# Building a graph's adjacency matrix from runs of 128 sorted edges per four destinations, with one-hots of 18 groups per comparison

## The edit

Groups become four destinations instead of 32, and a group's edges are one run of 128 consecutive edges. The edges are loaded as 1,326 overlapping rows of 128, one every 32 edges, 11 to a partition. VectorE finds, for all 630 groups at once, the last row that starts at an edge below the group (a product with ones sums the comparisons) and makes a one-hot of it over the rows; TensorE then picks the run's fields (source tile and destination, source in its tile, group) by products with these one-hots, so that each edge of a run lies in one partition and each group in one column. Each value is written twice side by side. One comparison then makes the one-hots of 18 groups, over two-byte pairs of an iota and of the doubled values, first 80 wide and then 128 wide. TensorE makes one product of 80 columns per group, six groups to a bank, and ScalarE stores a bank of 480 columns at a time. GpSimd has no part in the build any more. The padded number of destinations ND goes from 2,560 to 2,520.

```diff
-    G, CAP = 32, 6
-    UG = 4
-    NG = UG * (-(-N // (UG * G)))
-    BA = 3
+    G, GR = 4, 32
+    UG, SU = 6, 3
+    BG = UG * SU
+    NG = BG * (-(-N // (BG * G)))
+    NU = NG // UG
     ND = NG * G
-    COMB = NT * G
-    CB = COMB // 2
+    US = NT * G
     ET = -(-E // P)
-    EB = -(-ET // P)
     EL = E - (ET - 1) * P
-    ETP = ET + CAP + 1
+    ER = (E - P) // GR + 2
+    EB = -(-ER // P)
+    HG = NG // 2
...
+        onehot_u = build(2 * BG * US // 2).bitcast(FP16).rearrange("p (b g n) -> p b g n", b=2, g=BG)
+        onehot_a = build(2 * BG * P // 2).bitcast(FP16).rearrange("p (b g n) -> p b g n", b=2, g=BG)
...
-        FT = 13
+        ST, FT = 8, 12
...
-                full_b = (ET - 1) // P
-                sp.dma_start(raw_[:, 0:full_b, :], e[0:full_b * P * P].rearrange("(b p e) -> p b e", p=P, e=P)) \
+                rows = (EB - 1) * P
+                sp.dma_start(raw_[:, 0:EB - 1, :], bass.AP(e.tensor, e.offset, [[GR, P], [GR * P, EB - 1], [1, P]])) \
                     .then_inc(S["edges_loaded"], 16)
-                rest = ET - 1 - full_b * P
-                sp.dma_start(raw_[0:rest, full_b, :],
-                             e[full_b * P * P:(ET - 1) * P].rearrange("(p e) -> p e", e=P)) \
+                sp.dma_start(raw_[0:ER - 1 - rows, EB - 1, :],
+                             bass.AP(e.tensor, e.offset + rows * GR, [[GR, ER - 1 - rows], [1, P]])) \
                     .then_inc(S["edges_loaded"], 16)
-                sp.dma_start(raw_[rest:rest + 1, full_b, 0:EL],
-                             e[(ET - 1) * P:E].rearrange("(p e) -> p e", p=1)).then_inc(S["edges_loaded"], 16)
+                sp.dma_start(raw_[ER - 1 - rows:ER - rows, EB - 1, :],
+                             e[E - P:E].rearrange("(p e) -> p e", p=1)).then_inc(S["edges_loaded"], 16)
...
+            for n in range(NU):
+                act.wait_ge(S["counts_done"], n + 1)
+                nc.scalar.copy(AT[:, :, n * UG * G:(n + 1) * UG * G].rearrange("p s (g d) -> p s g d", d=G),
+                               ps[n % 4][:, 0:UG * US].rearrange("p (g s d) -> p s g d", g=UG, s=NT)) \
+                    .then_inc(S["counts_stored"], 1)
...
-            def pair_field():
+            def rows_below():
                 dve.wait_ge(S["edges_loaded"], 96)
...
+                nc.vector.tensor_copy(first[:, :], draw[:, :, 0]).then_inc(S["first_ready"], 1)
                 dve.wait_ge(S["first_ready"], 1)
-                dve.wait_ge(S["iota_ready"], 10)
+                dve.wait_ge(S["iota_ready"], 12)
                 for b in range(EB):
-                    nc.vector.tensor_scalar(less[:, b, :], iota_first, first[:, b:b + 1], None, ALU.is_gt) \
+                    nc.vector.tensor_scalar(less[:, b, :], begin[:, :], first[:, b:b + 1], None, ALU.is_gt) \
                         .then_inc(S["less_done"], 1)
-            def starts_and_table():
+            def source_fields():
+                nc.vector.tensor_scalar(f_i, sraw, log_p, None, ALU.arith_shift_right).then_inc(S["edge_fields"], 1)
+                nc.vector.tensor_scalar(f_j, draw, G - 1, None, ALU.bitwise_and).then_inc(S["edge_fields"], 1)
+                dve.wait_ge(S["edge_fields"], 2)
+                nc.vector.scalar_tensor_tensor(out=edge_u.rearrange("p b e -> p (b e)"),
+                                               in0=f_i.rearrange("p b e -> p (b e)"), scalar=float(G),
+                                               in1=f_j.rearrange("p b e -> p (b e)"), op0=ALU.mult, op1=ALU.add) \
+                    .then_inc(S["edge_fields"], 1)
+            def other_fields():
+                nc.vector.tensor_scalar(sraw, sraw, P - 1, None, ALU.bitwise_and).then_inc(S["edge_fields"], 1)
+                nc.vector.tensor_scalar(draw, draw, log_g, None, ALU.arith_shift_right).then_inc(S["edge_fields"], 1)
+                dve.wait_ge(S["edge_fields"], 5)
+                nc.vector.tensor_copy(edge_a, sraw).then_inc(S["edge_fields"], 1)
+                nc.vector.tensor_copy(edge_g, draw).then_inc(S["edge_fields"], 1)
+            def start_rows():
                 dve.wait_ge(S["starts_sum"], 1)
...
+                for h in range(2):
+                    nc.vector.tensor_scalar(start[:, h * HG:(h + 1) * HG], ps[h][:, 0:HG], -1.0, 0.0,
+                                            ALU.add, ALU.max).then_inc(S["start_ready"], 1)
+                dve.wait_ge(S["start_ready"], 2)
+                for b in range(EB):
+                    nc.vector.tensor_scalar(less[:, b, :], start[:, :], row_no[:, b:b + 1], None, ALU.is_equal) \
+                        .then_inc(S["row_hot"], 1)
+            def window_pairs():
+                dve.wait_ge(S["fields_done"], 3)
+                for h in range(2):
+                    g_ = slice(h * HG, (h + 1) * HG)
+                    nc.vector.tensor_tensor(inside[:, g_], ps[6 + h][:, 0:HG], group[:, g_], ALU.is_equal) \
+                        .then_inc(S["inside_ready"], 1)
+                for h in range(2):
+                    g_ = slice(h * HG, (h + 1) * HG)
+                    nc.vector.tensor_copy(pair_u[:, g_, :], ps[h][:, 0:HG].unsqueeze(2).to_broadcast([P, HG, 2])) \
+                        .then_inc(S["pair_ready"], 1)
+                dve.wait_ge(S["inside_ready"], 2)
+                for h in range(2):
+                    g_ = slice(h * HG, (h + 1) * HG)
+                    nc.vector.scalar_tensor_tensor(out=start[:, g_], in0=ps[4 + h][:, 0:HG], scalar=1.0,
+                                                   in1=inside[:, g_], op0=ALU.add, op1=ALU.mult) \
+                        .then_inc(S["start_ready"], 1)
+                dve.wait_ge(S["start_ready"], 4)
+                nc.vector.tensor_copy(pair_a[:, :, :], start[:, :].unsqueeze(2).to_broadcast([P, NG, 2])) \
+                    .then_inc(S["pair_ready"], 1)
...
+                if t == 6:
+                    rows_below()
+                if t == 7:
+                    source_fields()
                 if t == 8:
...
+                    other_fields()
+                if t == ST + 2:
+                    start_rows()
+                if t == FT + 4:
+                    window_pairs()
...
+            def halves(ap, count):
+                return ap.rearrange("p (n o) -> p n o", o=2).unsqueeze(1).to_broadcast([P, BG, count, 2])
+            dve.wait_ge(S["pair_ready"], 3)
+            for n in range(NG // BG):
+                if n >= 2:
+                    dve.wait_ge(S["counts_done"], (n - 1) * SU)
+                g_ = slice(n * BG, (n + 1) * BG)
+                for hot, iota, pair, w in ((onehot_u, iota_u, pair_u, US), (onehot_a, iota_a, pair_a, P)):
+                    nc.vector.tensor_tensor(hot[:, n % 2].rearrange("p g (n o) -> p g n o", o=2),
+                                            halves(iota[:, :], w // 2),
+                                            pair[:, g_, :].unsqueeze(2).to_broadcast([P, BG, w // 2, 2]),
+                                            ALU.is_equal).then_inc(S["hot_ready"], 1)
...
+                if t == ST:
+                    pe.wait_ge(S["less_done"], EB)
+                    for h in range(2):
+                        for b in range(EB):
+                            ins = nc.tensor.matmul(ps[h][:, 0:HG], ones_h[:, :], less[:, b, h * HG:(h + 1) * HG],
+                                                   start=(b == 0), stop=(b == EB - 1))
+                    ins.then_inc(S["starts_sum"], 1)
                 if t == FT:
...
+                    pe.wait_ge(S["row_hot"], EB)
+                    pe.wait_ge(S["edge_fields"], 7)
+                    for bank, f in ((0, edge_u), (4, edge_a), (6, edge_g)):
+                        for h in range(2):
+                            for b in range(EB):
+                                ins = nc.tensor.matmul(ps[bank + h][:, 0:HG], f[:, b, :],
+                                                       less[:, b, h * HG:(h + 1) * HG],
+                                                       start=(b == 0), stop=(b == EB - 1))
+                        ins.then_inc(S["fields_done"], 1)
...
+            pe.wait_ge(S["pair_ready"], 3)
             sum_norms(0)
-            pe.wait_ge(S["starts_done"], 1)
...
+            for n in range(NU):
+                if n % SU == 0:
+                    pe.wait_ge(S["hot_ready"], 2 * (n // SU + 1))
+                if n >= 4:
+                    pe.wait_ge(S["counts_stored"], n - 3)
+                for i in range(UG):
+                    g = n % SU * UG + i
+                    ins = nc.tensor.matmul(ps[n % 4][:, i * US:(i + 1) * US], onehot_a[:, n // SU % 2, g, :],
+                                           onehot_u[:, n // SU % 2, g, :], start=True, stop=True)
+                ins.then_inc(S["counts_done"], 1)
```

More of the change, by code:

```diff
@@ L167, in build @@
             return rz[:, cut2[0] - n32:cut2[0]]
[L169 to L194, removed]
@@ L196, in graph_layer_kernel @@
-        wd32 = Wd[:, :, :, :].rearrange("p a k n -> p (a k n)")
```

(156 more changed lines are left out.)

## The program it belongs to

```python
xn = _layernorm(x)
h = xn
for W, b in ((W0, b0), (W1, b1), (W2, b2)):
    m = concatenate([h[dst], h[src] - h[dst]], axis=-1) @ W + b
    s = segment_sum(m, dst, num_segments=N)
    h = relu(s / maximum(count_of_dst, 1)[:, None])      # kept in xs
x = x + concatenate(xs, axis=-1) @ Wf + bf + linear_attention(xn, Wqkv, Wout, gamma)
x = x + gated_recurrence_over_nodes(_layernorm(x), U_*, V_*, b_*)
```

## Where the time went without the edit

| | |
|---|---|
| median of 3 runs | 1599.83 us (1599.05 to 1600.32) |
| span of the profiled execution | 1598.5 us |
| PE, DVE, ACT, POOL busy | 89%, 56%, 36%, 10% |
| build of AT, 192 to 414 us: PE, DVE, ACT, POOL busy | 145.8, 188.2, 171.0, 135.4 us |
| granted TensorE clock, 35 to 70 us, and 192 to 414 us | 1.00, 0.99 of full speed |
| one weight load of 128x128 f16 in the build, mean | 98 ns |
| shortest landing of a transfer on the page | 2.8 us |

### Its profile

The page is one execution under the profiler, slowest core; times in us unless marked ns, Lnnn a source line. Parts: engine busy times, 40 slices in busy tenths (PEclk is TensorE's granted clock), DMA queues, the critical chain, the costliest instruction groups (busy, mean ns, idle before and its releaser), DMA issues.

```text
span 1598.5 us, 38781 instructions
## 1 busy us (share of the span) xinstructions
PE 1425.4 (89%) x13438; PEld 1032.1 (65%) x13438; DVE 893.9 (56%) x3041; ACT 573.1 (36%) x2036; POOL 158.3 (10%) x359
## 2 busy tenths in 40 slices
PE   5888866666799999999998999999999999999997
PEld 2465334433344444444456699999999999999995
DVE  5576888888463322241243366666655555555555
ACT  2343377777200110020004744444433333333331
POOL 0030166666100000000000000000000000000000
PEclk9889999999999999999999955555565666656665
DMA  3100000000000000000001000000000000000001
GB/s 106 40 1 1 14 0 0 0 0 0 1 1 1 7 7 0 0 1 0 0 0 40 1 0 0 0 1 0 0 1 2 0 0 0 0 1 0 0 0 66
DMA packets 12727, 11.63 MB, mean 7 GB/s; under 512 B 2148, under 2 KB 12420, under 8 KB 12676
## 3 DMA queue, kind: packets, MB, share of 16 engines
q1 hardware_dynamic: 12676, 10.97, 2.2%
HBM read 8.41 MB, written 2.56 MB: 7 GB/s over the span
## 4 chain that ended last, share of the span: by engine, by line
PE 63%; DVE 14%; POOL 8%; issue 7%; ACT 6%; POOLq 3%; DMA 0%; DVEq 0%; ACTq 0%
PE bank L1376 16%; PE bank L1320 15%; PE bank L1388 12%; PE bank L1141 9%; POOL work L453 4%; DVE Yp L1069 3%; PE bank L1364 3%; PE bank L1340 3%; ACT Yp L651 2%; POOL work L449 2%; POOLq L444 2%; ACT Yp L642 2%; PE bank L1264 1%; PE bank L1218 1%; DVE Yp L1075 1%
## 5 line engine op out<-in xcount | busy, mean ns | idle before, releaser
L1376 PE MATMUL bank<-AT,ident 128*128 (+1 forms) x1878 | 437.4, 399 | 1.2 <-DVE AT L1049 1.2
L1376 PEld LDWEIGHTS bank<-AT,ident 128*128 128x128 f32 x1878 | 387.8, 300 | 1.7 <-DVE AT L1049 1.7
L1388 PE MATMUL bank<-Yp,rz 128*128 128x32 f16 x5952 | 296.2, 189 | 26.1 <-DVE Yp L1075 19.0
L1388 PEld LDWEIGHTS bank<-Yp,rz 128*128 128x128 f16 x5952 | 278.9, 107 | 44.8 <-DVE Yp L1075 29.7
L1320 PE MATMUL bank<-AT,Yp 128*128 (+1 forms) x1200 | 261.5, 379 | 7.5 <-issue 3.6
L1320 PEld LDWEIGHTS bank<-AT,Yp 128*128 (+1 forms) x1200 | 117.1, 98 | 153.6 <-issue 15.6
L1069 DVE TENSOR_TENSOR_SCAN Yp<-Yp 128x128 f32<-128x128 f32 x312 | 132.6, 425 | 142.9 <-ACT Yp L645 133.1
L642 ACT ACTIVATE Yp<-bank 128x64 f32<-128x64 f32 x312 | 71.4, 229 | 313.7 <-PE bank L1388 313.7
L1388 PE MATMUL bank<-Yp,Wd 128*128 128x32 f16 x2208 | 175.4, 186 | 0.0
L1388 PEld LDWEIGHTS bank<-Yp,Wd 128*128 128x128 f16 x2208 | 150.2, 105 | 0.0
L921 DVE TENSOR_SCALAR rz<-iota_u,work 128x640 f16<-128x640 f16 x480 | 148.8, 380 | 0.0
(11 more groups left out here) (194 smaller groups left out, 1541.4 us busy)
## 6 DMA issues: line engine op xcount, KB each, us to landing
out<-X SPq DMA_DIRECT2D x4, 512.0 KB
X<-in_x SPq DMA_DIRECT2D x3, 640.0 KB, 6.0
Wcat<-in_L_gnn_Wf SPq DMA_DIRECT2D x4, 256.0 KB, 3.1
AT<-in_L_mix_Wqkv SPq DMA_DIRECT2D x1, 768.0 KB, 8.4
Wcat<-in_L_gnn_W SPq DMA_DIRECT2D x3, 256.0 KB, 2.8
Wd<-in_L_gnn_W SPq DMA_DIRECT2D x3, 256.0 KB, 4.2
X<-in_x SPq DMA_DIRECT2D x1, 512.0 KB, 8.4
out<-X SPq DMA_DIRECT2D x1, 384.0 KB
```

Of the source, the lines that this page charges most:

```text
L1376: nc.tensor.matmul(ps[2 * g + u % 2][:, 0:GW], ident[:, :], row[:, g * GW:(g + 1) * GW], start=True, stop=False, skip_group_check=True)
L1388: ins = nc.tensor.matmul(bank[:, o:o + CH], w[:, k, col(b)], h[:, u % 2, k * CH:(k + 1) * CH], start=False, stop=last and k == KH - 1, ski ...
```

## Timing with the edit

The changed kernel took 54,203.66 us (median of 4 runs, 54,197.90 to 54,225.48), the kernel before 1,599.44 us: a ratio of 33.89, with a 95% interval of 33.84 to 33.94.

The account below looks back on a forecast made before the run. VectorE alone was taken to pace the new build loop, TensorE the key and value products; minus 141 us for the build, plus 16 and minus 5 gave 130 us less, 1470 us, range 1452 to 1505.

Parts of the forecast that it names:

- four destinations somewhere do not fit in their 128 edges: In the build: the degree total then misses and the slow general path runs, about 20,000 us; chance of slower 0.03.
- The price of the general path: After a missed degree total: 333 tiles for 5 chunks and 4 passes, at least 2.8 us per transfer, about 20,000 us.
- The sum: Whole kernel on its fast path: build, key and value products and last destination chunk together 130 us less, 1470 us.
- first graph products to degrees: build of the adjacency: Adjacency build: 221 us of rounds become 80 us, a 77 us loop paced by VectorE plus 3 us tail; minus 141 us.
- key and value stage up to the first graph products: Key and value products: 88 added products 12 us, TensorE waits some 5 us, less the old transposes; plus 16 us.
- last chunk of 472 columns, three layers: Last destination chunk shrinks from 512 to 472 columns: minus 1.6 us of 20.9 in each of three layers, minus 5 us.
- The rate of the comparison: VectorE's build loop: two-byte comparisons at twice the four-byte rate of 1.05 ns an element, 2.2 us a step; otherwise 1537 us.
- The added work in front: Key and value products: 88 products, 12 us; about 15 us of VectorE work in gaps makes TensorE wait some 5 us.

## Review

### Why the prediction was wrong

**The main cause.** The changed kernel fills the unused places of its edge table, 82 of 1,408 rows, with destination 0. Those rows count as beginning below every group but the first, so every start but the first lies 82 rows, or 2,624 edges, too far, and the build finds 80 of the 42,500 edges. The degree total fails its test, and the general path runs: 6,660 rounds, one behind the other, of 4.8 us (counting) or 9.0 us (gathering). With that fill set to 8192 and nothing else changed the kernel took 1,464.2 us instead of 54,203.66; with the fill left at 0 and the test asking for 80 edges it took 1,467.26 us, which shows the number; with the fill left and 83 instead of 1 taken from the count of rows below a group it took 1,462.38 us.

**The step that failed.** The prediction named the general path as the way to a slower kernel and gave it a chance of 0.03, with one condition: that four destinations somewhere do not fit in their 128 edges. That condition does not occur in this input, since with the fill mended the total is met with the same runs of 128 edges. The total hangs on the starts of the groups too, and the starts on the fill, which the change turned from 1 << 20 into 0. The prediction took the starts as right and put this risk at nothing without a reason; the runs show that it alone sends the kernel down the general path. The chance was that of one cause out of several.

**The price of the general path** was set at about 20,000 us, at one shortest transfer of 2.8 us a round. The rounds take 4.8 and 9.0 us, since they have more in series: a counting one has a transfer of 2.3 us, two VectorE operations, a product and the issue; a gathering one has transfers of 2.3 and 2.9 us, four products of 1.9 us together, and the issue. The kernel before, with its test set to fail, took 54,532.04 us, so the price is that of the path and not of the change.

**The sum was right for the path it was made for.** It said 1470 us; with the fill mended the kernel took 1,464.2. Term by term, between the traces of the kernel before and of the mended one:

| term | said | measured |
|---|---|---|
| first graph products to degrees: build of the adjacency | -141 us | -146.7 us (223.4 to 76.7) |
| key and value stage up to the first graph products | +16 us | +14.9 us (their end at 190.0, then 204.9) |
| last chunk of 472 columns, three layers | -5 us | -4.8 us (17.27 + 3.43 to 15.93 + 3.18, times 3) |
| degrees | none | +1.2 us (21.77 to 22.97) |
| together | -130 us | -135.4 us, and -135.1 by the medians |

**The rate of the comparison** was the open point of that sum: no row had a comparison of two two-byte tensors, and 1537 us was named for the four-byte rate. With each value repeated by step 0 instead of in pairs the loop of comparisons took 141.3 us instead of 73.1 and the kernel 1,530.49 us. By lengths of 1,440 and 2,304 the cost is 1.04 ns an element unpaired and 0.52 ns paired. The Trainium skill says the same: "VectorE: DVE Perf Modes" (section "The perf-mode tier table") gives a two-tensor operation on two-byte data twice the four-byte rate and no more, and "Vector Engine (DVE) Microarchitecture Reference" (section 5.1) notes that a single element read over and over with step 0 as one of two two-byte sources falls back to the slow rate. Both agree with these runs.

**The added work in front**, which counts the rows and picks the runs during the key and value products, cost TensorE 88 products of 13.9 us together (3.14 and 10.73), where 12 was forecast, and two waits on VectorE of 3.2 us together, where some 5 was: the two misses nearly cancel in the +16. It need not lie there: with two fields packed into one, and the products placed where TensorE waits for the weight norms and between the context products, the build's loop began 16.4 us earlier than with the fill alone and the kernel took 1,443.8 us, 0.903 of the kernel before (0.9015 to 0.9045).

### What to carry to other kernels

Where a kernel has a slow path behind a test of its own result, the first question to a change of the fast path is whether the test still holds, and each value that goes into it is to be followed through the diff: sizes, starts, fills, types. Filler must be a value that the search passes over and that every later type can hold; here 8192 is above all destinations, and its group, 2048, still fits fp16. For one-hots of many groups in one VectorE operation, store each value twice and compare in pairs: that halved the comparison (a loop of 73.1 us instead of 141.3), while the same operation over a step of 0 ran at the four-byte rate.

### What the runs showed of the hardware beside that

Through the new build TensorE was granted 0.52 of full speed, about the lower of its two levels (1.2 of 2.4 GHz), with 48.2 us busy in 76.0, where the old build had 0.99, with 145.8 busy in 222.0. In the build itself TensorE still waits for VectorE (28.1 us in all). Behind it the degrees had 0.93 and took 22.97 us instead of 21.77. The first chunk of the first layer's aggregation had 0.91 and took 19.12 us instead of 17.43, but that cost nothing: the second chunk began 22.5 us after the first in both kernels, behind VectorE's reciprocals of the degrees.

```profile
206.00:282.00 76.00, 48.21 (x632) 41.55 (x633) 73.35 (x71) 51.91 (x105) 0.00 (x0) 0.52 0.03 8
281.50:304.60 23.10, 22.96 (x100) 10.11 (x100) 5.16 (x9) 0.00 (x1) 0.00 (x0) 0.93 0.00 0
308.00:327.40 19.40, 19.19 (x81) 8.53 (x82) 19.40 (x13) 0.00 (x0) 0.00 (x0) 0.91 0.01 2
```

These are stretches of the kernel with the fill of 8192: start and end, length, busy us (and instructions) of PE, PEld, DVE, ACT and POOL, granted clock, DMA share, GB/s. Through the general path, where TensorE is busy for a fifth of the time, the clock stayed at 0.50.
